# Centring tokens as soon as their mean is known, variance on GpSimd, and a new sharing of the attention operands among the engines

### What is the reference?

```python
def _layernorm(x, axis=-1, eps=1e-05):
    m = jnp.mean(x, axis=axis, keepdims=True)
    v = jnp.var(x, axis=axis, keepdims=True)
    return (x - m) / jnp.sqrt(v + eps)

# x (2048, 256) f32; adj (2048, 2048) of 0 and 1; W_sa, W_gcnb (256, 256)
def reference(x, adj, W_sa, a_sa, W_gcnb, b_gcnb, Wa, ba, Wb, bb):
    t = jnp.maximum(_layernorm(x, axis=-1), 0.0)
    attn_a = sigmoid(concatenate([adj @ t, t], axis=1) @ Wa.T + ba)
    attn_b = sigmoid(concatenate([adj @ t, t], axis=1) @ Wb.T + bb)
    h = t @ W_sa
    scores = (h @ a_sa[0, :256])[:, None] + (h @ a_sa[0, 256:])[None, :]
    e = jnp.where(adj != 0, jnp.exp(-jax.nn.leaky_relu(scores, 0.01)), 0.0)
    attn = e / (jnp.sum(e, axis=1, keepdims=True) + 1e-05)
    x_b = adj @ (t @ W_gcnb) + b_gcnb
    return x + sigmoid(attn_a * (attn @ h) + attn_b * x_b)
```

### Which lines change?

Tokens are centred as 2x minus twice the mean as soon as the two half-means of `bn_stats` are added; the scale 1/std (kept as half of it, by a factor 4 under the root) moves behind the products, into the copies out of PSUM. The sums of squares are combined on GpSimd instead of by `bn_aggr` on VectorE. Tokens are turned in five parts (2, 2, 4, 4, 4 blocks), into separate banks for the first two, and the last part is turned after the second tile; products from number 22 on use two PSUM banks. Of the body, ScalarE computes the exponential twice (once to `e_hi`, once to `score`), VectorE subtracts to `e_lo`, and GpSimd copies the adjacency. Warm-up transposes fall from 24 + 6 to 16. The bias loads move from ScalarE's queue to SyncE's.

```diff
-    RUNS = [range(0, GROUP), range(GROUP, 2 * GROUP), range(2 * GROUP, JB)]
-    UNIT_BANKS = 4
+
+    PARTS = [range(0, 2), range(2, 4), range(4, 8), range(8, 12), range(12, 16)]
+    MEANS = [range(0, 2), range(2, 4), range(4, 6), range(6, 8), range(8, 10), range(10, 12), range(12, 14), range(14, 16)]
...
-    WARM = 24
+
+    NARROW = 22
+    WARM = 16
...
-        hnT_out = bank[4:6]
+        hnT_out = [bank[4:6], bank[6:8], bank[4:6], bank[4:6], bank[2:4]]
...
-        w_saT_out = bank[6]
-        small_out = bank[7]
+        w_saT_out = bank[2]
+        small_out = bank[3]
...
-            first = 0 if j // GROUP < GROUPS - 1 else 1
-            return UNITS_A_GROUP * (j // GROUP) + (0 if g == first else GROUP) + j % GROUP
+
+            if j // GROUP < 2:
+                return UNITS_A_GROUP * (j // GROUP) + g * GROUP + j % GROUP
+            return UNITS_A_GROUP * (j // GROUP) + j % GROUP // 2 * 4 + (1 - g) * 2 + j % 2
+
+        def bank_number(u):
+            return u % 4 if u < NARROW else u % 2
...
-            def normalise(g, *members):
-                pool.wait_ge(rstd_ready, run_of(g) + 1)
+            def centre_tokens(*blocks):
+                g = blocks[0] // GROUP
+                pool.wait_ge(mean_ready, means_of(blocks[-1]) + 1)
                 if g >= 2:
-                    pool.wait_ge(xn_turned, DC * (g - 1))
-                for i in members:
-                    b = g * GROUP + i
-                    last = nc.gpsimd.tensor_scalar(xn[:, g % 2, i, :], x_sb[:, b, :], rstd[:, b:b + 1],
-                                                   neg_mean_rstd[:, b:b + 1], ALU.mult, ALU.add)
+                    pool.wait_ge(xn_turned, DC * g)
+                for b in blocks:
+                    last = nc.gpsimd.tensor_scalar(xn[:, g % 2, b % GROUP, :], x_sb[:, b, :], 2.0, twice_mean[:, b:b + 1],
+                                                   ALU.mult, ALU.subtract)
                 last.then_inc(xn_pool_ready, 1)
...
+            def add_squares(p):
+
+
+                blocks = slice(PARTS[p].start, PARTS[p].stop)
+                pool.wait_ge(stats_ready, PARTS[p].stop)
+                nc.gpsimd.tensor_tensor(mean_diff[:, blocks], stats[:, blocks, 1], stats[:, blocks, 4],
+                                        ALU.subtract).then_inc(diff_ready, 1)
+                nc.gpsimd.tensor_tensor(squares[:, blocks], stats[:, blocks, 2], stats[:, blocks, 5], ALU.add)
+                pool.wait_ge(diff_ready, p + 1)
+                nc.gpsimd.tensor_scalar(mean_diff[:, blocks], mean_diff[:, blocks], (D / 4.0) ** 0.5, None,
+                                        ALU.mult).then_inc(diff_scaled, 1)
+                pool.wait_ge(diff_scaled, p + 1)
+                nc.gpsimd.tensor_tensor(mean_diff[:, blocks], mean_diff[:, blocks], mean_diff[:, blocks],
+                                        ALU.mult).then_inc(diff_squared, 1)
+                pool.wait_ge(diff_squared, p + 1)
+                nc.gpsimd.tensor_tensor(squares[:, blocks], mean_diff[:, blocks], squares[:, blocks],
+                                        ALU.add).then_inc(squares_ready, 1)
...
-            def low_part(n):
-                pool.wait_ge(e_hi_ready, n + 1)
+            def take_adj(n):
+                wait_piece(pool, n)
                 if n >= RING:
                     pool.wait_ge(tile_summed, n - RING + 1)
-                nc.gpsimd.tensor_tensor(e_lo[:, n % RING], score[:, n % SCORE_RING], e_hi[:, n % RING].bitcast(f32),
-                                        ALU.subtract).then_inc(e_lo_ready, 1)
+                nc.gpsimd.tensor_copy(adjT[:, n % RING], turned(n)).then_inc(adjT_ready, 1)
...
-            normalise(0, 2)
+            add_squares(0)
             split_w_sa()
+            add_squares(1)
+            pool.wait_ge(x_loaded[2], 16)
+            load_piece(0)
             split_w_cat(0, slice(0, D))
             split_w_cat(1, slice(D, CAT))
-            pool.wait_ge(x_loaded[2], 16)
-            load_piece(0)
-            normalise(1, 2, 3)
+            centre_tokens(7)
+            add_squares(2)
             pool.wait_ge(x_loaded[-1], 16)
             load_piece(1)
-            normalise(2, *range(GROUP))
-            normalise(3, *range(GROUP))
+            centre_tokens(8, 9)
+            centre_tokens(10, 11)
+            add_squares(3)
             load_piece(2)
+            add_squares(4)
             for n in range(SPLIT):
-                low_part(n)
+                take_adj(n)
+            centre_tokens(12, 13)
+            centre_tokens(14, 15)
...
-            def standard_deviation(run):
-                act.wait_ge(var_ready, run + 1)
-                tokens = slice(RUNS[run].start, RUNS[run].stop)
-                nc.scalar.activation(std[:, tokens], mean_var[:, tokens, 1], ACT.Sqrt, bias=LN_EPS).then_inc(std_ready, 1)
...
+            def standard_deviation(p):
+
+                act.wait_ge(squares_ready, p + 1)
+                tokens = slice(PARTS[p].start, PARTS[p].stop)
+                nc.scalar.activation(std[:, tokens], squares[:, tokens], ACT.Sqrt, scale=4.0 / D,
+                                     bias=4.0 * LN_EPS).then_inc(std_ready, 1)
+
+            def centre_tokens(*blocks):
+
+                act.wait_ge(mean_ready, means_of(blocks[-1]) + 1)
+                nc.scalar.activation(neg_twice_mean[:, 0:len(blocks)], twice_mean[:, blocks[0]:blocks[-1] + 1], ACT.Copy,
+                                     scale=-1.0).then_inc(neg_mean_ready, 1)
+                act.wait_ge(neg_mean_ready, 1)
+                for i, b in enumerate(blocks):
+                    last = nc.scalar.activation(xn[:, b // GROUP % 2, b % GROUP, :], x_sb[:, b, :], ACT.Identity,
+                                                bias=neg_twice_mean[:, i:i + 1], scale=2.0)
                 last.then_inc(xn_act_ready, 1)
...
-                    nc.scalar.activation(h_hi[:, j, 0:D], unit_bank(u)[:, 0:D], ACT.Copy).then_inc(unit_hi_taken, 1)
+                    act.wait_ge(rstd_ready, part_of(j) + 1)
+                    nc.scalar.activation(h_hi[:, j, 0:D], unit_bank(u)[:, 0:D], ACT.Identity,
+                                         scale=rstd[:, j:j + 1]).then_inc(unit_hi_taken, 1)
...
-            def exponential(n):
+            def exponentials(n):
                 act.wait_ge(leak_ready, n + 1)
+                if n >= RING:
+                    act.wait_ge(tile_summed, n - RING + 1)
+                nc.scalar.activation(e_hi[:, n % RING], score[:, n % SCORE_RING], ACT.Exp,
+                                     scale=-1.0).then_inc(e_hi_ready, 1)
                 nc.scalar.activation(score[:, n % SCORE_RING], score[:, n % SCORE_RING], ACT.Exp,
                                      scale=-1.0).then_inc(e_ready, 1)
 
-            def take_adj(n):
-                wait_piece(act, n)
-                if n >= RING:
-                    act.wait_ge(tile_summed, n - RING + 1)
-                nc.scalar.activation(adjT[:, n % RING], turned(n), ACT.Copy).then_inc(adjT_ready, 1)
...
-            standard_deviation(0)
-            normalise(0, 3)
             act.wait_ge(w_sa_loaded, 16)
             nc.scalar.activation(w_sa_hi[:, :, :], w_sa_sb[:, :, :], ACT.Copy).then_inc(w_sa_hi_ready, 1)
+            hidden_hi(0)
             act.wait_ge(w_sa_turned, 1)
             nc.scalar.activation(w_saT[:, :, :], w_saT_out[:, :].rearrange("p (k d) -> p k d", k=DC),
                                  ACT.Copy).then_inc(w_saT_ready, 1)
-            hidden_hi(0)
+            standard_deviation(0)
+            hidden_hi(1)
+            standard_deviation(1)
+            h_high(0)
             act.wait_ge(w_gcnb_loaded, 16)
             nc.scalar.activation(w_cat_hi[:, :, 0:D], w_cat[:, :, 0:D], ACT.Copy).then_inc(w_cat_hi_ready, 1)
+            h_high(1)
             act.wait_ge(w_cols_ready, 1)
             nc.scalar.activation(w_cat_hi[:, :, D:CAT], w_cat[:, :, D:CAT], ACT.Copy).then_inc(w_cat_hi_ready, 1)
-            h_high(0, 1)
-            standard_deviation(1)
             h_high(2)
-            normalise(1, 0, 1)
             h_high(3)
-            act.dma_start(b_all[:, 0:D], b_gcnb.unsqueeze(0).broadcast_to([P, D])).then_inc(bias_loaded, 16)
-            act.dma_start(b_all[:, D:D + 1], ba.unsqueeze(0).broadcast_to([P, 1])).then_inc(bias_loaded, 16)
-            act.dma_start(b_all[:, D + 1:SUM], bb.unsqueeze(0).broadcast_to([P, 1])).then_inc(bias_loaded, 16)
-            g_high(0, 1)
-            hidden_hi(1)
-            g_high(2, 3)
+            centre_tokens(4, 5)
+            g_high(0)
+            hidden_hi(2)
+            standard_deviation(2)
+            g_high(1, 2, 3)
             h_high(4)
...
-            h_high(5, 6)
-            standard_deviation(2)
+            h_high(5, 6, 7)
+            g_high(4)
+            standard_deviation(3)
+            g_high(5)
+            hidden_hi(3)
+            g_high(6, 7)
+            standard_deviation(4)
```

(330 more changed lines are left out.)

75 lines of the change are left out of this document (45 added, 30 removed).

### Where does the old version spend its time?

One profiled execution on the slowest core, in us unless ns is written; L12 is line 12 of the kernel. 1 busy time (PEld: TensorE's weight loads), 2 busy tenths in 40 slices (PEclk: granted clock), 3 DMA queues, 4 the chain that ended last, 5 costly groups with the idle time before them and its releaser, 6 DMA issues.

```text
span 203.3 us, 4459 instructions
## 1 busy us (share of the span) xinstructions
PE 192.4 (95%) x1563; PEld 189.2 (93%) x1563; DVE 179.6 (88%) x322; ACT 153.8 (76%) x348; POOL 136.9 (67%) x118
## 2 busy tenths in 40 slices
PE   6998698999999999999999999999999999999990
PEld 7888687999999999999999999999999999999990
DVE  2579669856788999999999999999999999999983
ACT  2657679857799996996699769886978797879401
POOL 1461442532579769966986798689859994998570
PEclk9999999999999999999999999999999999999998
DMA  5949985264066646765676568646796675210011
GB/s 165 329 65 162 123 161 112 55 102 107 0 102 110 101 110 103 161 102 109 98 173 111 93 108 165 126 83 124 151 94 115 118 158 109 48 52 3 0 53 52
DMA packets 43485, 21.91 MB, mean 108 GB/s; under 512 B 34620, under 2 KB 39368, under 8 KB 43464
## 3 DMA queue, kind: packets, MB, share of 16 engines
q1 hardware_dynamic: 38656, 13.11, 28.6%
q0 software_dynamic: 4352, 8.39, 28.2%
q10 hardware_dynamic: 456, 0.14, 0.3%
HBM read 19.54 MB, written 2.10 MB: 106 GB/s over the span
## 4 chain that ended last, share of the span: by engine, by line
PE 64%; issue 12%; POOL 10%; DVE 8%; ACT 4%; POOLq 1%; DVEq 0%
PE bank L891 12%; PE bank L893 11%; PE bank L892 11%; PE bank L877 11%; PE bank L878 11%; POOL e_lo L316 6%; PE bank L816 4%; PE bank L769 3%; DVE e_hi L596 2%; POOL xn L297 1%; DVE hnT_lo L563 1%; DVE score L589 1%; ACT hnT_hi L383 1%; POOLq L62 1%; ACT h_hi L389 1%
## 5 line engine op out<-in xcount | busy, mean ns | idle before, releaser
L316 POOL TENSOR_TENSOR e_lo<-score,e_hi 128x512 fp32r<-128x512 f32 x64 | 100.5, 1570 | 44.2 <-DVE e_hi L596 42.9
L891 PE MATMUL bank<-h_hi,e_hi 128*128 128x258 f32 x256 | 73.1, 285 | 0.5 <-POOL e_lo L316 0.4
L893 PE MATMUL bank<-h_hi,e_lo 128*128 128x258 f32 x256 | 72.2, 282 | 0.0
L892 PE MATMUL bank<-h_lo,e_hi 128*128 128x256 f32 x256 | 71.9, 281 | 0.0
L596 DVE CAST e_hi<-score 128x512 fp32r<-128x512 f32 x64 | 68.5, 1071 | 1.9 <-ACT score L414 1.9
L408 ACT ACTIVATE score<-score,own 128x256 f32<-128x256 f32 x128 | 58.4, 507 | 14.9 <-DVE score L589 13.5
L877 PE MATMUL bank<-g_hi,adjT 128*128 128x258 f32 x256 | 64.3, 283 | 1.0 <-ACT g_hi L396 1.0
L878 PE MATMUL bank<-g_lo,adjT 128*128 128x258 f32 x256 | 64.2, 283 | 0.0
L589 DVE SCALAR_TENSOR_TENSOR score<-adj_turned,left_all 128x512 f32<-128x512 bf16 x64 | 57.7, 902 | 0.0
L891 PEld LDWEIGHTS bank<-h_hi,e_hi 128*128 128x128 f32 x256 | 48.3, 188 | 1.5 <-POOL e_lo L316 1.3
L877 PEld LDWEIGHTS bank<-g_hi,adjT 128*128 128x128 f32 x256 | 48.4, 189 | 1.2 <-issue 1.2
(11 more groups left out here) (71 smaller groups left out, 211.5 us busy)
## 6 DMA issues: line engine op xcount, KB each, us to landing
adj_cast<-in_adj_dram POOLq DMA_DIRECT2D x16, 512.0 KB, 6.0
out_dram<-y SPq DMA_DIRECT2D x7, 256.0 KB, 2.4
x_sb<-in_x_dram SPq DMA_DIRECT2D x3, 512.0 KB, 7.0
x_sb<-in_x_dram SPq DMA_DIRECT2D x2, 256.0 KB, 2.9
adj_turned<-adj_cast SPq DMA_TRANSPOSE x32, 2.8
w_sa_sb<-in_L_gnn_W_sa_dram SPq DMA_DIRECT2D x1, 256.0 KB, 4.5
w_cat<-in_L_gnn_W_gcnb_dram SPq DMA_DIRECT2D x1, 256.0 KB, 4.9
out_dram<-y SPq DMA_DIRECT2D x2, 128.0 KB, 1.7
```

What stands on the lines that cost most here:

```text
L316: nc.gpsimd.tensor_tensor(e_lo[:, n % RING], score[:, n % SCORE_RING], e_hi[:, n % RING].bitcast(f32), ALU.subtract).then_inc(e_lo_ready, 1)
L891: nc.tensor.matmul(acc[:, 0:SUM], hi, h_hi[:, j, :], start=j == 0, stop=False)
L892: nc.tensor.matmul(acc[:, 0:D], hi, h_lo[:, j, :], start=False, stop=False)
L893: last = nc.tensor.matmul(acc[:, 0:SUM], lo, h_hi[:, j, :], start=False, stop=j == JB - 1)
```

### How fast was the old version?

| | before |
|---|---|
| median of 3 runs | 205.34 us (205.11 to 205.62) |
| the profiled execution's own time | 205.34 us |
| span of the profile | 203.3 us |
| TensorE matmul busy | 192.4 us (95%), 1563 instructions |
| VectorE (DVE) busy | 179.6 us (88%), 322 |
| ScalarE (ACT) busy | 153.8 us (76%), 348 |
| GpSimd (POOL) busy | 136.9 us (67%), 118 |
| mean granted TensorE clock | 0.996 of full |

### Did it help?

Change in run time: -1.5%.

| | before | after |
|---|---|---|
| median | 205.43 us | 202.4 us |
| span of the profile | 203.3 us | 200.4 us |
| busy TensorE, VectorE, ScalarE, GpSimd | 192.4, 179.6, 153.8, 136.9 us | 190.9, 168.9, 155.9, 100.4 us |

The ratio is 0.985 (95% interval 0.9831 to 0.987). The time lies in the forecast range, 0.7 us above the forecast.

The account below looks back on a forecast made before the run. The prediction took TensorE to bound the body, gaining 0 there; 1.0 and 2.0 us in the head and 0.6 us at the end sum to 3.6 us, so 205.34 - 3.6 = 201.7 us, range 199.6 to 204.6.

Parts of the forecast that it names:

- the four terms of its sum: Body 0, start of the head 1.0 us, idle TensorE between 20 and 25 us 2.0 us, end 0.6 us.
- the tail: Last 8 us: GpSimd without the subtraction reaches its shift sooner and releases VectorE's last work, until last matmuls bound: 0.6 us.
- the head: Before about 35 us: products start some 2 us sooner, 1.0 us left at second turn; cheaper GpSimd normalisation, 2.0 us.
- the body: Tile loop: TensorE busy throughout 100 to 120 us, matmuls unchanged, so relieving VectorE and GpSimd buys nothing: 0.
- both terms: Head: 1.0 us at the second turn of tokens, and 2.0 us from TensorE's idle time between 20 and 25 us.
- The other side: Head's tile phase: ScalarE's extra work with two PSUM banks stalls TensorE over 3 us; about 207 us; slower 0.11.

### Why was the prediction right, with most of its terms mis-sized?

The forecast of 201.7 us (199.6 to 204.6), faster, was met by 202.4 us. Of the four terms of its sum only the last, 0.6 us for the tail, was sized right, and the total came out near by luck: the head was counted 2.45 us too high and the body 1.75 us too low.

- **The body, counted as 0, gave 1.75 us, and this is the main cause of the gain** (of 2.90 us in the profiles; the head gave 0.55 and the tail 0.60). The step that failed: TensorE was seen busy for all of 100 to 120 us, VectorE's 19.79 us of 20 was read as harmless, and so relief of VectorE and GpSimd was worth nothing. That ScalarE only swaps one pass for another held (103.8 us busy before and 104.8 after, from tile 9 to tile 60), but ScalarE was not the limit. VectorE and GpSimd together could not keep TensorE's pace. In the kernel before, the low parts came every 19.93 us for 8 tiles against TensorE's 19.16, so that their lead fell from 3.09 us at tile 16 to 0.77 at tile 40. This hid the slow pace from 64 to 141 us; then TensorE lost 1.60 us up to tile 60 and 0.15 behind it. Two kernels with the old sharing and the new head show it bare: 19.9 to 20.2 us for each 8 tiles, and 126.7 us from tile 9 to tile 60 against 122.16. With only the sharing changed the stretch took 122.15 us. The traces also show where the old pair lost its time: a rounding of 0.41 us on VectorE took 1.38 us typically, because it ended only behind GpSimd's subtraction of 1.29 to 1.75 us, which in turn needed the rounding's result. The new sharing takes both operations away at once, so no run shows the worth of this meeting by itself.
- **The head was counted as 3.0 us and was worth 0.55 us at tile 9.** The first product did start 2.15 us sooner, as forecast (about 2). The turn of the second group of tokens came 0.38 us sooner, not 1.0, and that of the third 2.15 us sooner, not the 3.0 that both terms add up to. Tile 0 began 2.69 us sooner (31.81 against 34.50), of which about 0.8 us is a turn that is now done later, so 1.9 us. Then 1.35 us went back: the step of tile 2 took 4.68 us, 0.72 more than in kernels with the same head that escaped it, and that of tile 8 took 3.04 us, 0.65 more than its 2.39. The stall of tile 8 is a round trip that the prediction did not walk: TensorE's spread of the left scores, ScalarE's three copies, leaky step and two exponentials, and VectorE's subtraction. The kernel before had the exponential of tile 8 ahead of the copies; with the exponentials put back there the stall was gone. In tile 2 VectorE's score argument was in flight for 3.12 us beside GpSimd's casts.
- **GpSimd's centring cost more than twice its old price, and this is what the head term lacked.** The prediction gave the centring no new price; before, four blocks took 2.17 us. They now began 4.53 us sooner (18.39 against 22.92) but took 4.54 us. The multiply-and-subtract form costs 1.14 us a block; written as multiply and add it costs 0.48 us. With that one change tile 9 began at 61.63 us, 3.0 us sooner than in the kernel before and so as far ahead as the head was forecast, and the whole kernel took 199.79 us.
- **The tail, forecast at 0.6 us, measured 0.60 us.** VectorE's last pass waited for GpSimd's shift before and waits for TensorE after. It does so too with only the sharing changed.
- **The other side.** The way to a slower time was seen in ScalarE's two exponentials and the two PSUM banks. With the new head and the old sharing, and so without the two exponentials, the kernel was slower, not faster. What could make the change slower was the meeting of GpSimd and VectorE: with the new sharing in the old head the kernel took 206.08 us, slower than before, since the first score argument took 3.83 us beside GpSimd's casts. With only those casts held back until the argument was written it took 203.49 us.

The new head needs the new sharing. The old sharing with the new head took 208.02 us even in its better arrangement, and its low parts show why: this head reaches the body with no lead (0.05 us at tile 8, against 2.78 in the kernel before), and the old sharing, slower than TensorE, cannot build one. The changed kernel has none at tile 8 either (0.06 us), but the new sharing is 2.79 us ahead at tile 16. The new sharing with the old head took 206.08, or 203.49 with the casts held back; both together took 202.4. On the new sharing the new head is worth between 1.1 us (203.49 - 202.4) and 3.7 us (206.08 - 202.4), depending on whether its different order of casts is counted as part of it.

Trainium skill, "SBUF — State Buffer", section "SBUF: two separate sides", says that VectorE and GpSimd contend for one pair of ports as an exclusive lock held for a whole instruction by whichever starts first; on VectorE's side this concerns an operation in a 2-port mode, or one with two SBUF inputs beside a GpSimd operation that reads SBUF. The cast agrees: begun at 145.14 us, it ended 0.29 us behind GpSimd's subtraction that had begun first. The score argument, which has two SBUF inputs, agrees in that it waited for whole casts, stretched from 0.68 to 3.83 us. It does not agree in the order: by the records it began at 27.68 us, ahead of the first cast at 27.95, and the casts passed it all the same. So it is not only the cast that is exposed. In most of the kernel before the argument began between two subtractions of GpSimd and kept its 0.68 us (46 of 64).

What stays open: why VectorE got no turn between the casts in tile 2, where the argument ended 0.55 us behind the last of four; why that meeting is missing from the profile of the kernel whose edit touches only tile 8; and how much of the body's loss the meeting of the rounding and the subtraction makes by itself.

### What carries over to other kernels?

A bottleneck engine at 100% does not show that the others are free. Look for one that is near 100% too, and compare its busy time with its shortest instance times the count. Measure how far ahead of the bottleneck its inputs are ready, early and late in a long loop, since a lead from the head can run out. When work moves to GpSimd, take its price from the same operation form, and place its runs of instructions where VectorE has nothing with two SBUF inputs pending. Test each half of a compound change by itself. Here each half as it first stood was slower than before (212.45 and 206.08 us), and only one further edit to the second, which holds back a few casts, showed that it is a gain.

### What did the runs show of the hardware?

- GpSimd's `tensor_scalar` over 128x256 f32 with a constant 2.0 and a per-token scalar took 1.15 us (median of 9) as multiply and subtract and 0.48 us as multiply and add, with the operands in the same places. With two per-token scalars, multiply and add, it took 0.54 us.
- Three GpSimd casts of 0.6 us, issued one behind the other, kept a VectorE instruction waiting through all three: in the changed kernel's body an argument of 0.68 us shows as 2.56 us at 119.14 us beside three casts from 119.42 us to 121.15 us. An engine's recorded busy time thus holds its waits for the other engine.
- In three such meetings the argument's record begins 0.27 to 0.29 us ahead of the first cast (27.68 and 27.95, 35.79 and 36.08, 119.14 and 119.42 us), and ends 0.55 us behind the end of the last cast that passed it (31.51 and 30.96, 38.91 and 38.36, 121.70 and 121.15 us).
